# Products and sums of a key block in one run, the inversion in three parts, and the sums over later tiles on GpSimd

**Trace summary.** One profiled execution on the slowest core, in us unless ns is written; L12 is line 12 of the kernel. 1 busy time (PEld: TensorE's weight loads), 2 busy tenths in 40 slices (PEclk: granted clock), 3 DMA queues, 4 the chain that ended last, 5 costly groups with the idle time before them and its releaser, 6 DMA issues. The chain is left out here.

```text
span 1905.3 us, 30530 instructions
## 1 busy us (share of the span) xinstructions
PE 1781.6 (94%) x9562; PEld 1171.8 (62%) x9562; DVE 1227.8 (64%) x2664; ACT 900.4 (47%) x1742; POOL 797.2 (42%) x724
## 2 busy tenths in 40 slices
PE   7999999799999999999999977989898989899986
PEld 6787787544444444444444435867686868677765
DVE  6646678457777777777777643565656565666664
ACT  2222322255555555555555533444444444444553
POOL 3100000133333333333333324666565757575675
PEclk9989999889999999999999997999999999999998
DMA  7556645734444555444444225111111121202000
GB/s 274 199 184 219 224 170 195 217 82 116 116 116 120 122 121 122 113 114 113 115 110 109 69 64 138 34 62 34 63 34 62 33 66 29 72 22 72 1 23 23
DMA packets 156316, 198.83 MB, mean 104 GB/s; under 512 B 14194, under 2 KB 80754, under 8 KB 155646
## 3 DMA queue, kind: packets, MB, share of 16 engines
q1 hardware_dynamic: 155646, 196.48, 36.2%
q10 hardware_dynamic: 512, 0.53, 0.1%
HBM read 117.78 MB, written 78.66 MB: 103 GB/s over the span
## 5 line engine op out<-in xcount | busy, mean ns | idle before, releaser
L1301 ACT ACTIVATE probsT<-ps_st 128x512 f32<-128x512 f32 (+3 forms) x768 | 343.7, 491 | 303.1 <-PE ps_st L1152 261.7
L1695 PE MATMUL bank<-h_part,guT 128*128 128x512 f32 x1408 | 397.4, 405 | 43.4 <-ACT acc L1773 14.2
L1888 DVE SCALAR_TENSOR_TENSOR acc<-bank,gsc,acc 128x512 f32<-128x512 f32 x352 | 263.9, 750 | 213.4 <-ACT acc L1773 139.7
L1695 PEld LDWEIGHTS bank<-h_part,guT 128*128 128x128 f32 x1408 | 269.0, 194 | 119.2 <-DVE acc L1888 22.9
L187 DVE CUSTOM_DVE_ANT_0 ps_r<-ps_r,lower 128x128 f32<-128x128 f32 (+1 forms) x480 | 229.1, 511 | 141.8 <-PE ps_r L174 141.4
L1704 PE MATMUL ps_y<-dnT,act_part 128*128 128x512 f32 x1056 | 306.4, 404 | 13.5 <-POOL act_part L1623 8.3
L1630 POOL TENSOR_TENSOR acc<-acc,second 128x512 f32<-128x512 f32 x176 | 232.3, 1326 | 143.2 <-DVE acc L1888 140.3
L174 PE MATMUL ps_r<-kstack,qstack 96*128 96x512 f32 (+1 forms) x720 | 275.7, 411 | 0.0
L174 PEld LDWEIGHTS ps_r<-kstack,qstack 96*128 96x128 f32 x720 | 131.0, 190 | 230.9 <-issue 111.7
L1152 PE MATMUL ps_st<-qstack,kstack 98*128 98x512 f32 (+2 forms) x768 | 267.3, 365 | 5.1 <-DMA qstack<-cT 5.1
L1704 PEld LDWEIGHTS ps_y<-dnT,act_part 128*128 128x128 f32 x1056 | 201.9, 193 | 66.6 <-POOL act_part L1623 11.8
(11 more groups left out here) (155 smaller groups left out, 2010.1 us busy)
## 6 DMA issues: line engine op xcount, KB each, us to landing
qstack<-q_hi SPq DMA_DIRECT2D x64, 256.0 KB, 4.4
kstack<-k_hi SPq DMA_DIRECT2D x64, 256.0 KB, 5.4
xh<-in_L_attn_x_dram SPq DMA_DIRECT2D x32, 256.0 KB, 4.1
q_hi<-qk_out SPq DMA_DIRECT2D x32, 256.0 KB, 2.1
q_lo<-qk_out SPq DMA_DIRECT2D x32, 256.0 KB, 2.7
k_hi<-qk_out SPq DMA_DIRECT2D x32, 256.0 KB, 2.1
k_lo<-qk_out SPq DMA_DIRECT2D x32, 256.0 KB, 2.5
v_rows<-v_out SPq DMA_DIRECT2D x32, 256.0 KB, 2.0
```

Of the source, the lines that this page charges most:

```text
L1301: act.activation(probsT[blk % RING][:, h, at:HALF], ps_st[u % RING][:, at:HALF], ACT.Exp).then_inc(exp_done, 1)
L1695: ins = pe.matmul(span.bank(unit)[:], guT[:, g, o:o + P], h_part[y][:, g, :], start=(y == 0), stop=(y == 1))
L1888: dve.scalar_tensor_tensor(out=a, in0=span.bank(unit)[:], scalar=gsc[:, o:o + 1], in1=a, op0=ALU.mult, op1=ALU.add).then_inc(dve_freed, 1)
```

**Old kernel.**

| | us |
|---|---|
| time, median of 3 runs | 1907.89 |
| profiled execution, its time | 1907.08 |
| its span | 1905.3 |
| TensorE busy (matmuls) | 1781.6 (94%) |
| VectorE busy | 1227.8 (64%) |
| ScalarE busy | 900.4 (47%) |
| GpSimd busy | 797.2 (42%) |

**Task.**

```python
scores = jnp.einsum('bthd,bshd->bhts', q, k)
mask = jnp.tril(jnp.ones((T, T), dtype=scores.dtype))
scores = scores * mask
attn = jax.nn.softmax(scores / T ** 0.5, axis=-1)
out = jnp.einsum('bhts,bshd->bthd', attn, v).reshape(B, T, H * Dh)
...
h = _layernorm(x, axis=-1) * (1 + ca) + sa
x = x + ga * _L0_attn_ref(h, L0_attn_Wq, L0_attn_Wk, L0_attn_Wv, L0_attn_Wo)
h = _layernorm(x, axis=-1) * (1 + cb) + sb
x = x + gb * _L0_ffn_ref(h, ...)
```

**Modification.** In a block with products, TensorE's order was: transposed score 0, unit, score 1, products, unit, score 2, sums, unit, score 3, units left. It becomes: score 0, unit, score 1, unit, products, sums, score 2, unit, score 3, unit. VectorE reads `ps_o` and `ps_sum` at the end of a block as before, but the three operations of the inversion now stand behind the first, second and third unit of the next block (in the last step, together at its start). ScalarE copies a half of `vbehind` in one operation in place of four chained ones, and GpSimd adds the first column of the tile behind in seven operations of 128 x 128 a step.

```diff
@@ -943,7 +943,7 @@
             max_loaded = [sem(f"max_loaded{i}") for i in range(2)]
             misc_done = sem("misc_done")
             misc_read = sem("misc_read")
-            vb_self = sem("vb_self")
+            carried = sem("carried")
             st_done = sem("st_done")
             exp_done = sem("exp_done")
             masked_done = sem("masked_done")
@@ -951,7 +951,8 @@
             rest_done = sem("rest_done")
             e0_capped = sem("e0_capped")
             o_read = sem("o_read")
-            inv_self = sem("inv_self")
+            few_done = sem("few_done")
+            few_inverted = sem("few_inverted")
             inv_done = sem("inv_done")
             attn_scaled = sem("attn_scaled")
             attn_high = sem("attn_high")
@@ -1084,8 +1085,19 @@
                     pool.affine_select(out=probsT[blk % RING][:, :, at:at + P], in_=probsT[blk % RING][:, :, at:at + P], compare_op=ALU.is_ge,
                                        fill=0.0, base=0, pattern=[[0, GH], [1, P]], channel_multiplier=-1).then_inc(masked_done, 1)
 
+                def carry(n, half):
+
+                    pool.wait_ge(misc_read, misc_no(n, ("behind", half)) + 1)
+                    for tile in range(half * SHORT + SHORT - 1, half * SHORT - 1, -1):
+                        done = (QT - 1) * (n + 1) + QT - 2 - tile
+                        if tile < QT - 1:
+                            wait(pool, carried, done)
+                            pool.tensor_tensor(vbehind[:, tile * P:(tile + 1) * P], vbehind[:, tile * P:(tile + 1) * P],
+                                               vbehind[:, (tile + 1) * P:(tile + 1) * P + 1].broadcast_to([P, P]), ALU.add).then_inc(carried, 1)
+
                 def add_masked(n, half):
 
+                    pool.wait_ge(carried, (QT - 1) * (n + 1))
                     pool.wait_ge(misc_read, misc_no(n, ("weight", 1)) + 1 if half else misc_no(n - 1, ("behind", 0)) + 1)
                     wait(pool, attn_stored[half], n * 2 * DMA)
                     pool.tensor_scalar(e0[:], e0[:], 1.0, None, ALU.min).then_inc(e0_capped, 1)
@@ -1125,6 +1137,10 @@
                             add_masked(n, 1)
                         if n >= 0 and blk == 8:
                             low_attention(n, 0)
+                        if n < STEPS - 1 and blk == 9:
+                            carry(n, 1)
+                        if n < STEPS - 1 and blk == 10:
+                            carry(n, 0)
                         if n < STEPS - 1 and blk == 11:
                             add_masked(n + 1, 0)
                 finish(STEPS - 1, 1)
@@ -1225,15 +1241,14 @@
                                 row_scores(pe, result_bank(("rows", n + 1, u)), n + 1, u)
 
                         if n >= 0:
-                            transposed_scores(n, blk, 0)
-                            next_unit()
-                            transposed_scores(n, blk, 1)
+                            for h in range(2):
+                                transposed_scores(n, blk, h)
+                                next_unit()
                             products(NBLK * n + blk - LAG, sums=False)
-                            next_unit()
-                            transposed_scores(n, blk, 2)
                             products(NBLK * n + blk - LAG, sums=True)
-                            next_unit()
-                            transposed_scores(n, blk, 3)
+                            for h in range(2, GH):
+                                transposed_scores(n, blk, h)
+                                next_unit()
                         while units:
                             next_unit()
                         if blk in MISC and (n >= 0 if blk < 3 else n < STEPS - 1):
@@ -1271,18 +1286,7 @@
                         ins = act.activation(e0[:], bank[:], ACT.Exp)
                     else:
                         wait(act, rest_done, rest_no(n, 1))
-                        for t in range(SHORT - 1, -1, -1):
-                            tile, r = half * SHORT + t, SHORT - 1 - t
-                            if r:
-                                act.wait_ge(vb_self, 2 * (SHORT - 1) * (n + 1) + (SHORT - 1) * (1 - half) + r)
-                            elif half == 0:
-                                act.wait_ge(misc_read, misc_no(n, ("behind", 1)) + 1)
-                            elif n < 0:
-                                act.wait_ge(table_done, 3)
-                            ins = act.activation(vbehind[:, tile * P:(tile + 1) * P], bank[:, t * P:(t + 1) * P], ACT.Identity,
-                                                 bias=vbehind[:, (tile + 1) * P:(tile + 1) * P + 1])
-                            if t:
-                                ins.then_inc(vb_self, 1)
+                        ins = act.activation(vbehind[:, half * HALF:(half + 1) * HALF], bank[:], ACT.Copy)
                     ins.then_inc(misc_read, 1)
 
                 def high_attention(n, half):
@@ -1325,19 +1329,35 @@
                     dve.wait_ge(rest_done, rest_no(n, half))
                     wait(dve, attn_done, 2 * (n - 1) + half + 1)
                     dve.tensor_tensor(attn[:, half, :], ps_o[:], rest[half][:], ALU.add).then_inc(o_read, 1)
-                    dve.tensor_tensor(total[half][:], ps_sum[:], total[half][:], ALU.add).then_inc(o_read, 1)
-
-                def invert(n, half):
-
-
-                    own = Count(inv_self, 2 * (2 * n + half))
+
+                def turn_sums(n, half):
+
+
                     dve.wait_ge(o_read, 2 * (2 * n + half + 1))
                     wait(dve, inv_done, 2 * n + half)
-                    own(dve.tensor_reduce(few[:], total[half][:].rearrange("p (c i) -> p c i", i=SQ), AX_X, ALU.max, apply_transpose=True))
-                    dve.wait_ge(inv_self, own.upto())
-                    own(dve.reciprocal(few[:], few[:]))
-                    dve.wait_ge(inv_self, own.upto())
+                    dve.tensor_reduce(few[:], total[half][:].rearrange("p (c i) -> p c i", i=SQ), AX_X, ALU.max, apply_transpose=True).then_inc(few_done, 1)
+
+                def invert(n, half):
+
+                    dve.wait_ge(few_done, 2 * n + half + 1)
+                    dve.reciprocal(few[:], few[:]).then_inc(few_inverted, 1)
+
+                def spread_inverses(n, half):
+
+                    dve.wait_ge(few_inverted, 2 * n + half + 1)
                     dve.transpose(total[half][:].rearrange("p (c i) -> p c i", i=SQ), few[:].unsqueeze(2).broadcast_to([P, HALF // SQ, SQ])).then_inc(inv_done, 1)
+
+                def read_sums(n, half):
+                    dve.wait_ge(o_read, 2 * (2 * n + half) + 1)
+                    dve.tensor_tensor(total[half][:], ps_sum[:], total[half][:], ALU.add).then_inc(o_read, 1)
+
+                def finish_sums(n, half, z):
+                    if z == 0:
+                        turn_sums(n, half)
+                    elif z == 1:
+                        invert(n, half)
+                    else:
+                        spread_inverses(n, half)
 
                 def first_residual(a):
                     dve.wait_ge(first_filled, a + 1)
@@ -1365,13 +1385,23 @@
                 for n in range(-1, STEPS):
                     for blk in range(NBLK):
                         if 0 <= n < STEPS - 1:
-                            for u in UNITS_OF[blk]:
+                            for z, u in enumerate(UNITS_OF[blk]):
                                 maximum(dve, result_bank(("rows", n + 1, u)), n + 1, u)
+                                if z < 3 and blk == LAG and n >= 1:
+                                    finish_sums(n - 1, 1, z)
+                                if z < 3 and blk == SHORT + LAG:
+                                    finish_sums(n, 0, z)
                             if blk == SHORT - 1:
                                 row_maxima(dve, n + 1, 0, (misc_done, misc_no(n, ("max", 1)) + 1))
                         if n >= 1 and blk == LAG - 1:
                             read_out(n - 1, 1)
-                            invert(n - 1, 1)
+                            read_sums(n - 1, 1)
+                        if n == STEPS - 1 and blk == LAG:
+                            for z in range(3):
+                                finish_sums(n - 1, 1, z)
+                        if n == STEPS - 1 and blk == SHORT + LAG:
+                            for z in range(3):
+                                finish_sums(n, 0, z)
                         if n == STEPS - 1 and blk in FIRST_WO:
                             first_residual(FIRST_WO[blk])
                         if n == STEPS - 1 and blk == FIRST_XHAT:
@@ -1380,7 +1410,7 @@
                                 dve.tensor_scalar(xhat[:, a, :], x1_first[:, a, :], mv[:, a, 0:1], rstd[:, a:a + 1], ALU.subtract, ALU.mult).then_inc(xhat_done, 1)
                         if n >= 0 and blk == SHORT + LAG - 1:
                             read_out(n, 0)
-                            invert(n, 0)
+                            read_sums(n, 0)
```

(4 more changed lines are left out.)

**Estimate beforehand.** The prediction took TensorE's own instruction order to bound attention. From 1907.9 us it subtracted 40 for one run's ends fewer per block and added back 10 for waits on VectorE: 1878 us, range 1856 to 1901 us.

**Outcome.** Faster: a run takes 3.3% less time than it did.

The kernel with the change takes 1845.38 us (median of 4 runs, 1843.27 to 1848.17) against 1907.85 us before: a ratio of 0.9673 with a 95% interval of 0.9661 to 0.9684, or 62.5 us less.

The account below looks back on a forecast made before the run.

Parts of the forecast that it names:

- TensorE's own instruction order sets the pace of attention: Attention steps: TensorE works almost without a gap, 223.96 of 227 us, VectorE 167.02 us, so TensorE's order sets the pace.
- the sums moved to GpSimd and ScalarE's shorter work count as zero: Attention: running sums on GpSimd and shorter ScalarE work lie off TensorE's path, so they count as zero.
- a run pays about 0.10 us on entry and 0.11 us on exit: Key blocks on TensorE: joining both runs spares one entry and one exit, 0.21 us a block, 40 us in all.
- some more may be saved: Key blocks on TensorE: a possible further saving between the last product and the first sum, given no size.
- 192 blocks: Attention: 12 blocks in each of 16 steps, each saving 0.21 us, 40 us in all.
- the 10 us taken back: Attention: about a quarter of the gain deducted for bunched row scores and first products waiting on VectorE's reads.
- this filling of VectorE's pauses: Attention on VectorE: the split inversion fills its pauses, given as why only a quarter, about 10 us, is taken back.
- The first products of a half: Attention: products of a new half wait up to 0.3 us for VectorE's read-out, which comes as late as before.
- The way to a slower kernel: Bunched row scores stall 0.3 us or more in 180 blocks, 54 us against 40 gained, 1922 us; chance of slower 0.11.

**Why the prediction was wrong.**

The main cause of the outcome is that a key block now has one run of 32-column matmuls (products, then sums) in place of two, and that a run's two ends cost about 0.33 us together. Moving a single row score of each block back into the middle of that run brought the time from 1845 us back to 1906 us, and the new order alone, without any companion, took 1856 us.

Right: TensorE's own instruction order sets the pace of attention (it was busy for 223.96 of 227 us), and the sums moved to GpSimd and ScalarE's shorter work count as zero. With ScalarE's four operations put back and GpSimd's sums left out, the period of a step stayed within 0.01 us, although GpSimd had become some 44 us less busy than it is in the changed kernel.

Wrong, the term that was mis-sized: "a run pays about 0.10 us on entry and 0.11 us on exit", 0.21 us a block and 40 us in all. The exit has two parts. The matmul behind the run takes 0.11 us longer, and that was counted; the run itself also lasts 0.11 us longer when full-array work follows (0.57 us for the products of 256 columns, against 0.46 with the sums behind them), and that was only named as "some more may be saved". With it the price is about 0.33 us, and 190 blocks give 63 us; 62.5 were measured. (The forecast counted 192 blocks, but the last two of attention had their runs side by side already.) That the two agree so closely is luck in part: by the rows one run fewer is worth 0.32 to 0.35 us, the wait of a half's first products also fell by about 0.5 us a step, and about as much was lost in small delays. Of the 33 us between forecast and outcome some 22 lie in this price. The trace of the kernel before already held the 0.46 us, in the last two blocks of attention, where nothing stands between products and sums.

The Trainium skill, page "TensorEngine Tiling (Array Packing)", section "Key Properties", states that changing the tiling mode, and not merely the tile, drains TensorE. The traces agree as far as they go: 0.33 us for the two ends of a run, and nothing comparable between products and sums, which share the mode and differ in weights and bank. What they show of the reason is that the weights of the first matmul of another kind are loaded only when that matmul starts, while those of the sums behind products are loaded 0.22 us ahead; a drain as such stands in no row.

Wrong as well: the 10 us taken back for row scores and first products that wait on VectorE. The wait for row maxima is real: with the new order alone, the inversion in one piece holds up the next row maxima, a step takes 43.13 us in place of 42.42, and the kernel 11 us more. But the change contains the cure, and with the inversion in three pieces between the maxima nothing was left to deduct. The prediction had named this filling of VectorE's pauses, and deducted all the same. The first products of a half, which it expected to wait for VectorE's read-out as before, wait about 0.1 and 0.16 us where they had waited some 0.34 and 0.40.

The way to a slower kernel, 0.3 us of bank waits in each of 180 blocks, did not come about: the largest sum of waits of row-score weight loads for VectorE fell from 52.0 to 7.4 us in 500 us. A run of 512 columns (0.88 us of products, 0.97 us of sums) keeps TensorE 1.9 us from making row scores, and in the timeline VectorE works off maxima and read-outs meanwhile.

**What to carry to other kernels.**

Where TensorE is the limit, count how often its order changes between column-tiled and full-array matmuls, and price a run by all three places: its entry, its own end, and the matmul behind it. A place in the trace where two such runs already touch gives the part inside the run before anything is tried on the chip (here 0.46 against 0.57 us). When matmuls that share a few banks are bunched to make runs longer, look at what the engine that frees these banks does in one piece, and spread that piece between its reads. A companion change that is worth nothing alone can still be worth 11 us beside the main one, so test it in both settings.

**What the runs showed of the hardware.**

A change between 32-column and full-array matmuls costs in three places: about 0.10 us ahead of the first 32-column matmul, 0.11 us on the last ones, and 0.11 us on the full-array matmul behind. The part inside the run is much the same for 256 columns (0.57 against 0.46 us) and for 512 (0.99 against 0.86 to 0.88), so in these rows it does not grow with the length of the matmuls. At either change the weights of the first matmul are loaded only when it starts, where in the same stretch others are loaded up to 0.23 us ahead.

A TensorE that the profile of attention shows 99% busy (223.96 of 227 us), at a granted clock of 1.00, still had 9% of a step to give (46.44 to 42.42 us) without one matmul fewer.
